# A four-layer graph network on one core: slot scatters moved into the joint stage, and a layer's update moved to TensorE and ScalarE

## The chip, the cores and the metric

The kernel runs on one core of a Trainium2 chip. The metric is the device time of one execution in microseconds. The program is one launch with a list of instructions for each engine: TensorE (PE), VectorE (DVE), ScalarE (ACT), GpSimd (POOL) and SyncE (SP, which only issues DMAs). The engines meet through semaphores that are written by hand.

## The reference

50,000 nodes with 128 features, 25,000 edges sorted by destination. Four layers follow one another, each as `x = layernorm(x + layer(x))`:

```python
x = _layernorm(x + _L0_gnn_ref(...))   # attention over hp = x @ W_fc.T, 8 heads; out[dst] = sum(alpha * hp[src]) + bias
x = _layernorm(x + _L1_gnn_ref(...))   # attention with W_src, W_dst; (sum @ W_out + b_out + x), normalised, * gamma + beta
x = _layernorm(x + _L2_gnn_ref(...))   # three rounds of x = x + sigmoid(gat_conv(x))
x = _layernorm(x + _L3_gnn_ref(...))   # edge network with two products, summed by source
```

All sums over edges are segment sums by destination (by source in the last). A node without edges gets only the bias and the node's own terms in each layer, so its whole way through the first three layers doesn't depend on other nodes.

## The kernel before

The edges are laid out as slots: 128 partitions by J = 196 columns, a column being a place in each partition's run of edges. ET = 4 columns make a group, so there are EG = 49 edge groups. The nodes come in 49 groups of 128 x 8 rows.

**Joint stage.** One loop written out by hand (`straight`: in step s each part works on group s minus its lag) does two things at once. For all nodes it computes what they become with no edges, through three layers (`node_a1` to `node_x3`), and stores the rows of each layer in DRAM (`t1`, `t2`, `t3`, `acc`). For the edges it gathers the source and the destination rows of x (`edge_rows`, eight indirect DMAs a step, issued by GpSimd), forms the products `h0` and the scores `S`. Each layer norm of a node group has its statistics on VectorE (`node_stats`, `node_stats4`) and its root on GpSimd (`node_root`: add epsilon, power of -0.5, and with a mean: negate it and multiply by the root). There are four roots a step, three of them with a mean.

**Slot table.** `slot_of_node` in DRAM says for each node in which slot its last edge stands. It is written by 196 indirect DMAs of GpSimd, one a column (`scatter_slot`): 49 of them one a step in the joint stage (`early_scatter`), 147 after it. Then 196 look-ups (`look_up`) read it for the source of each edge into `gsrc`.

**First layer's sums and update.** Beside those, VectorE does the softmax (`softmax(0)`), loads the products back (`h0` into `H`), weighs and scans them (`scan_messages`) and runs the update (`slot_update(0)`) over the 49 edge groups: `aggregate` adds what crosses from another partition (line 702), weighs by 1/sum (708), adds the destination's row of x (714) and the bias (715) and takes the statistics (595, 598). `out0` takes the reciprocal of ScalarE's square root (`sqrt0`, 1276) and scales (602). SyncE loads the rows ahead (2032) and stores the results (2036) into the slot rows of `t1`.

**Second layer.** GpSimd starts to gather from `t1` with `gsrc` when the look-ups and the stores of `t1` have landed. This stage is not changed.

Each engine's order is the order in which its block is written; `hold` waits for a semaphore. `Chain` counts an engine's own instructions: `inc` counts, `link` counts and waits for the instruction's end.

## Time and profile before

| | us |
|---|---|
| median of three runs | 4836.19 |
| lowest and highest | 4814.24, 4856.51 |
| profiled execution, own time | 4829.92 |
| its span | 4828.2 |
| TensorE, VectorE, ScalarE, GpSimd busy in the span | 2434.2, 3225.0, 2055.9, 3534.9 |

No engine is busy for more than 73% of the span, and the stages have different limits. So the profile is read by stretch, and in each stretch one looks for the engine that doesn't wait. DMA-issuing instructions of GpSimd that go through an index are counted as busy, with a short gap ("issue") ahead of each.

### The profile page before, as it was taken

To read this page: it belongs to the slowest core of one execution; us is meant where nothing else is said; L and a number is where in the kernel's file an instruction comes from. 1 tells how busy PE (TensorE), PEld (TensorE's weight loads), DVE (VectorE), ACT (ScalarE), POOL (GpSimd) and SP (SyncE) were. 2 spreads that over 40 slices of the span, in tenths; PEclk is the share of its full clock that TensorE was granted. 3 is DMA by queue.
4 is the path that set the end of the run, shared out by engine and by line. 5 is a ranking of instruction groups with operands and counts; after the bars stand their busy time and mean duration, and the time that the engine had idled before them with its cause. 6 is when DMAs were issued, how large, how long until landed. Compare 5 with 4: busy or idle time off the path is not lost. (4 is left out here: it accounts for less than half of the span.)

```text
span 4828.2 us, 65933 instructions
## 1 busy us (share of the span) xinstructions
PE 2434.2 (50%) x14491; PEld 1940.3 (40%) x14491; DVE 3225.0 (67%) x11814; ACT 2055.9 (43%) x5047; POOL 3534.9 (73%) x3621
## 2 busy tenths in 40 slices
PE   2888888888900004742664554440000058988900
PEld 1777777767700004741553443440000035555500
DVE  5888888888659886789775776765444444445444
ACT  2777777777700002321664443442222222222266
POOL 5888888888577777732776776768777777777654
PEclk9999999999955557976997666665555579999955
DMA  2455545545541223310333774554333334444366
GB/s 88 157 193 197 187 174 193 197 180 179 195 127 33 83 83 89 94 47 22 110 111 113 219 230 152 184 170 130 112 110 114 102 92 85 83 87 88 66 221 208
DMA packets 342925, 640.15 MB, mean 133 GB/s; under 512 B 62657, under 2 KB 173870, under 8 KB 342700
## 3 DMA queue, kind: packets, MB, share of 16 engines
q1 hardware_dynamic: 244384, 498.82, 30.3%
q0 software_dynamic: 91296, 113.23, 11.1%
q10 hardware_dynamic: 7020, 25.60, 1.4%
q8 instruction: 80, 1.31, 0.1%
q14 instruction: 145, 1.19, 0.1%
HBM read 292.56 MB, written 348.92 MB: 133 GB/s over the span
## 5 line engine op out<-in xcount | busy, mean ns | idle before, releaser
L1878 POOL DMA_INDIRECT work<-t,gsrc x588 | 641.5, 1091 | 181.2 <-issue 170.7
L1119 ACT ACTIVATE work<-ps 128x512 f32<-128x512 f32 (+4 forms) x1017 | 511.3, 540 | 610.4 <-PE ps L1418 214.0
L1766 POOL DMA_INDIRECT work<-t,gsrc x392 | 405.8, 1035 | 119.5 <-issue 119.2
L1969 POOL DMA_INDIRECT acc<-work,idx_add x196 | 311.1, 1587 | 130.5 <-ACT work L1119 76.9
L1418 PE MATMUL ps<-wext,H 128*128 128x130 f32 x2352 | 378.2, 303 | 0.0
L1418 PEld LDWEIGHTS ps<-wext,H 128*128 128x128 f32 x2352 | 366.4, 218 | 25.1 <-issue 17.6
L1794 POOL TENSOR_TENSOR rs<-rs,half 128x8 f32<-128x8 f32 x196 | 360.4, 1839 | 16.3
L911 DVE TENSOR_TENSOR S<-work,S 128x7 f32<-128x7 f32 x84 | 14.1, 167 | 479.9 <-DMA work<-t,gsrc 479.9
L1654 PE MATMUL ps<-ident,colv 128*1 128x128 f32 x3 | 1.0, 339 | 610.7 <-DVE colv L1003 610.7
L1913 POOL DMA_INDIRECT acc<-work,dscat x196 | 253.6, 1294 | 70.3 <-issue 70.3
L1294 ACT ACTIVATE work<-work,B 128x128 f32<-128x128 f32 x588 | 190.2, 391 | 266.0 <-DVE work L955 263.1
L1418 PE MATMUL ps<-H,wext 128*128 128x512 f32 x588 | 279.8, 598 | 9.6 <-ACT H L1119 9.6
L1783 POOL DMA_INDIRECT slot_of_node<-slot_i,dscat x196 | 232.2, 1184 | 62.5 <-issue 62.5
L1766 POOL DMA_INDIRECT work<-in_x,src_i x196 | 225.8, 1152 | 64.0 <-issue 64.0
L1253 ACT ACTIVATE work<-ps 128x390 f32<-128x390 f32 (+1 forms) x441 | 182.3, 467 | 209.1 <-DMA t<-work 198.6
L1766 POOL DMA_INDIRECT gsrc<-slot_of_node,src_i x196 | 217.4, 1109 | 64.5 <-issue 63.1
L1766 POOL DMA_INDIRECT work<-in_x,dstc x196 | 212.8, 1086 | 53.4 <-issue 53.4
L1418 PE MATMUL ps<-wext,work 128*128 128x130 f32 x1180 | 248.3, 365 | 1.4 <-ACT work L1119 1.4
L1654 PEld LDWEIGHTS ps<-ident,colv 128*1 128x1 f32 x3 | 0.2, 79 | 611.3 <-DVE colv L1003 611.3
L764 DVE BATCH_NORM_STATS2 st<-H 128x6 f32<-128x128 f32 x1176 | 241.8, 278 | 5.0
L1287 ACT ACTIVATE F<-F 128x21 f32<-128x21 f32 x84 | 18.7, 222 | 530.0 <-DVE F L922 530.0
L1442 PE MATMUL ps<-ident,work 128*128 128x128 f32 x196 | 31.8, 286 | 420.2 <-DMA work<-t,gsrc 374.5
(337 smaller groups left out, 8832.1 us busy)
## 6 DMA issues: line engine op xcount, KB each, us to landing
t<-work SPq DMA_DIRECT2D x144, 520.0 KB
t<-H SPq DMA_DIRECT2D x96, 512.0 KB, 4.0
work<-t SPq DMA_DIRECT2D x84, 455.0 KB, 5.2
work<-t SPq DMA_DIRECT2D x147, 256.0 KB
sums_now<-work SPq DMA_DIRECT2D x84, 448.0 KB, 2.6
t<-work SPq DMA_DIRECT2D x56, 455.0 KB, 3.2
H<-in_x SPq DMA_DIRECT2D x48, 512.0 KB
acc<-H SPq DMA_DIRECT2D x48, 512.0 KB, 5.0
```

The lines of the kernel that those rows point to most:

```text
L764: last = v.bn_stats(st[:, which, i, :], src_of(i))
L1119: a.activation(to, of, ACT.Copy).then_inc(sem_, 1)
L1253: a.activation(drow[:, n % 4, 3 * k:3 * k + w, :], PS[2 + k][:, 0:w * EXT].rearrange("p (j e) -> p j e", e=EXT), ACT.Copy, scale=2.0).then ...
L1294: last = a.activation(gate[:, b, r, :], gate[:, b, r, :], ACT.Tanh, scale=l_inv[:, lo + r:lo + r + 1])
L1418: return t.matmul(to, w, m, start=start, stop=stop)
L1442: t.transpose(PS[b][:, i * P:(i + 1) * P], hbuf[:, slot, i, :], ident[:])
L1766: q.indirect_dma_start(out=to, out_offset=None, in_=table, in_offset=bass.IndirectOffsetOnAxis(ap=rows_, axis=0)).then_inc(sem_, 16)
L1783: q.indirect_dma_start(out=slot_of_node[:, :], out_offset=bass.IndirectOffsetOnAxis(ap=dscat[:, j:j + 1], axis=0), in_=slot_i[:, j:j + 1], ...
L1794: c.inc(q.tensor_tensor(root_of, root_of, half[:], ALU.pow))
L1878: q.indirect_dma_start(out=got[:, n % 3, i, :], out_offset=None, in_=t2[k - 2][:, :], in_offset=bass.IndirectOffsetOnAxis(ap=gsrc[:, lo + ...
L1913: q.indirect_dma_start(out=acc[:, :], out_offset=bass.IndirectOffsetOnAxis(ap=dscat[:, lo + i:lo + i + 1], axis=0), in_=x3o[:, b, i, :], i ...
L1969: q.indirect_dma_start(out=acc[:, :], out_offset=bass.IndirectOffsetOnAxis(ap=idx_add[:, g % 2, i:i + 1], axis=0), in_=bufb[:, g % 2, i, : ...
```

## The change

In the joint stage all 196 slot scatters are issued, four a step, at three places of the step; the loop after the stage has nothing left (`range(EG * EARLY, J)` is empty). The addition of epsilon and the negation of the mean move from GpSimd's `node_root` to VectorE, behind each group of statistics (`prepare_root`: the negated mean into `nmr`, epsilon added in place). `node_root` keeps the power and the last multiplication.

In the first layer's update TensorE adds the terms in PSUM, in one of four banks (PS[2] to PS[5]) by turns: `rows0` puts the bias (a sixth row of `b3`, as a bf16 product) and the destination's row of x (an f32 product with the identity) into the bank one step ahead, `sum0` adds VectorE's weighted sum (another f32 product). VectorE takes the statistics from PSUM (`stats0`), then the reciprocal and the negated mean times root (`root0`). ScalarE scales out of PSUM into the buffer to be stored (`scale0`). The loops are unrolled four times instead of twice, and a store follows its load by three steps instead of two. The lines of other names shift by 4 to 31 places.

```diff
@@ -454,12 +458,12 @@
...
 
         MV = ET + 11
-        AGG = [4 + 1 + 2 + 2 * ET, ET + 1]
-        XO = [ET + 1, 1]
...
@@ -695,40 +699,35 @@
...
-                    if k == 0:
-                        hold(dve, s_cl[k][b], r * CLD[k] + CLD[k])
...
-                        hold(dve, s_wt, g - 1)
+                    if not first:
+                        hold(dve, (s_x0s, s_wt)[k], g - 1)
                     hg = H[:, bass.ds(g * ET, ET), 0:D]
...
-                    if k == 0:
-                        c.sync()
-                        c.link(v.tensor_tensor(to, to, bufa[:, b, 0:ET, :], ALU.add))
-                        c.inc(v.tensor_tensor(to, to, bc(bias_bc[:], ET), ALU.add))
-                        stats(c, lambda i: bufc[:, b * ET + i, :], ET, 0, b)
                     c.finish()
 
-                def stored_before(g, b, r, first):
-                    if not first:
...
+                def stats0(g, b, r, first, slot):
+                    c = Chain(dve, s_x0v)
+                    c.start(g, 2 * ET)
+                    hold(dve, s_x0s, g + 1)
+                    stats(c, lambda i: PS[2 + slot][:, i * D:(i + 1) * D], ET, 0, b)
+                    c.finish()
+
+                def root0(g, b, r, first):
+                    c = Chain(dve, s_x0r)
+                    c.start(g, 2)
                     hold(dve, s_rc[0], g + 1)
                     c.link(v.reciprocal(rs[:, 0, b, 0:ET], rs[:, 0, b, 0:ET]))
-                    stored_before(g, b, r, first)
-                    scale(c, lambda i: bufc[:, b * ET + i, :], lambda i: bufb[:, b, i, :], ET, 0, b)
+                    c.inc(v.scalar_tensor_tensor(nmr[:, b, 0:ET], mvs[:, 0, b, 0:ET, 0], -1.0, rs[:, 0, b, 0:ET],
+                                                 ALU.mult, ALU.mult))
                     c.finish()
-
 
                 def y1(g, b, r, first):
...
@@ -750,28 +749,36 @@
...
-                skewed(dve, {0: [(aggregate, 0), (out0, 1)],
-                             1: [(aggregate, 0), (y1, 1), (z1, 2)]}[k])
+                if k == 0:
+                    skewed(dve, [(by_two(aggregate), 0), (by_two(stats0, True), 1), (by_two(root0), 2)], 4)
+                else:
+                    skewed(dve, [(aggregate, 0), (y1, 1), (z1, 2)])
...
             dv = Chain(dve, s_dv)
 
-            def node_stats(src_of, which, b):
+            def prepare_root(last, which, b, at_):
+                dv.link(last)
+                if at_ is not None:
+                    dv.inc(v.tensor_scalar(nmr[:, at_ + b, :], mvs[:, which, b, :, 0], -1.0, None, ALU.mult))
+                dv.inc(v.tensor_scalar(mvs[:, which, b, :, 1], mvs[:, which, b, :, 1], LN_EPS, None, ALU.add))
+
+            def node_stats(src_of, which, b, at_=None):
                 dv.sync()
                 for i in range(NT):
                     last = v.bn_stats(st[:, which, i, :], src_of(i))
                 dv.link(last)
                 for i in range(NT):
                     last = v.bn_aggr(mvs[:, which, b, i, :], st[:, which, i, :])
-                dv.inc(last)
+                prepare_root(last, which, b, at_)
 
             def node_a1(g, b, r, first):
...
@@ -1270,11 +1277,20 @@
...
             def sqrt0(g, b, r, first):
-                hold(act, s_agg[0], g * AGG[0] + AGG[0])
+                hold(act, s_x0v, g * (2 * ET) + 2 * ET)
                 if not first:
-                    hold(act, s_xo[0], g * XO[0] - XO[0])
+                    hold(act, s_xo[0], g - 1)
                 a.activation(rs[:, 0, b, 0:ET], mvs[:, 0, b, 0:ET, 1], ACT.Sqrt, bias=eps[:, 0:1]).then_inc(s_rc[0], 1)
-            groups(act, sqrt0)
+
+            def scale0(g, b, r, first, slot):
+                hold(act, s_x0r, g * 2 + 2)
+                if not first:
+                    hold(act, s_cs[0][b], r * 16)
+                for i in range(ET):
+                    last = a.activation(bufb[:, b, i, :], PS[2 + slot][:, i * D:(i + 1) * D], ACT.Identity,
+                                        scale=rs[:, 0, b, i:i + 1], bias=nmr[:, b, i:i + 1])
+                last.then_inc(s_xo[0], 1)
+            skewed(act, [(by_two(sqrt0), 1), (by_two(scale0, True), 2)], 4)
             for q in range(2):
...
@@ -1432,6 +1448,18 @@
...
+            def rows0(g, b, r, first, slot):
+                hold(pe, s_cl[0][b], r * CLD[0] + CLD[0])
+                if not (isinstance(g, int) and g < 4):
+                    hold(pe, s_xo[0], g - 3)
+                bank = PS[2 + slot][:, :]
+                mm(bank, ones3[:], b3[:, 5, 0:D].unsqueeze(1).broadcast_to([P, ET, D]), stop=False)
+                mm(bank, ident[:], bufa[:, b, 0:ET, :], start=False, stop=False).then_inc(s_x0a, 1)
+
+            def sum0(g, b, r, first, slot):
+                hold(pe, s_agg[0], g * AGG[0] + AGG[0])
+                mm(PS[2 + slot][:, :], ident[:], bufc[:, b * ET:(b + 1) * ET, :], start=False).then_inc(s_x0s, 1)
+
...
@@ -1787,25 +1816,27 @@
...
                 def body(g, b, r, first):
                     c = Chain(pool, s_rd[which])
-                    c.start(g, 4 if with_mean else 2)
-                    root_of, var, mean = rs[:, which, b, :], mvs[:, which, b, :, 1], mvs[:, which, b, :, 0]
+                    c.start(g, 2 if with_mean else 1)
+                    root_of = rs[:, which, b, :]
                     pool.wait_ge(s_dv, mark[ready, g])
-                    c.link(q.tensor_scalar(root_of, var, LN_EPS, None, ALU.add))
-                    c.inc(q.tensor_tensor(root_of, root_of, half[:], ALU.pow))
+                    c.inc(q.tensor_tensor(root_of, mvs[:, which, b, :, 1], half[:], ALU.pow))
                     if with_mean:
-                        c.inc(q.tensor_scalar(nmr[:, at_ + b, :], mean, -1.0, None, ALU.mult))
                         c.sync()
                         c.inc(q.tensor_tensor(nmr[:, at_ + b, :], nmr[:, at_ + b, :], root_of, ALU.mult))
                     c.finish()
                 return body
 
-            def early_scatter(g, b, r, first):
-                scatter_slot(g)
+            EARLY = 4
+
+            def early_scatter(n):
+                def body(g, b, r, first):
+                    scatter_slot(g * EARLY + n)
+                return body
 
             pool.wait_ge(s_slots, 16)
-            straight([(node_root(1, "a2", False, 0), 2), (edge_rows(0), 0), (node_root(0, "a1", True, 4), 1), (edge_rows(1), 0), (edge_rows(2), 0),
-                      (node_root(2, "a3", True, 2), 2), (node_root(3, "st", True, 0), 4), (edge_rows(3), 0), (early_scatter, 0)])
-            for j in range(EG, J):
+            straight([(node_root(1, "a2", False, 0), 2), (edge_rows(0), 0), (early_scatter(0), 0), (node_root(0, "a1", True, 4), 1), (edge_rows(1), 0), (edge_rows(2), 0), (early_scatter(1), 0),
+                      (node_root(2, "a3", True, 2), 2), (node_root(3, "st", True, 0), 4), (edge_rows(3), 0), (early_scatter(2), 0), (early_scatter(3), 0)])
+            for j in range(EG * EARLY, J):
                 scatter_slot(j)
 
             def look_up(g, b, r, first):
@@ -2028,7 +2060,7 @@
...
-                            hold(sp, s_agg[k], (g - 1) * AGG[k])
+                            hold(sp, s_x0a, g - 1)
...
@@ -2038,7 +2070,7 @@
...
-                skewed(sp, {0: [(load_, 0), (store, 2)],
+                skewed(sp, {0: [(load_, 0), (store, 3)],
                             1: [(load_, 0), (store, 4), (store_rows, 7)]}[k])
...
```

GpSimd in the joint stage, from the gathers behind the root of `node_a1` to the end of a step. Line 1766 is a gather of x, 1783 the slot scatter, 1793 to 1798 a root. Before:

```order
L1766 DMA work<-in_x,src_i 128x128 x2
L1766 DMA work<-in_x,dstc 128x128 x2
L1793 TENSOR_SCALAR rs<-mvs 128x8
L1794 TENSOR_TENSOR rs<-rs,half 128x8
L1796 TENSOR_SCALAR nmr<-mvs 128x8
L1798 TENSOR_TENSOR nmr<-nmr,rs 128x8
L1793 TENSOR_SCALAR rs<-mvs 128x8
L1794 TENSOR_TENSOR rs<-rs,half 128x8
L1796 TENSOR_SCALAR nmr<-mvs 128x8
L1798 TENSOR_TENSOR nmr<-nmr,rs 128x8
L1766 DMA work<-in_x,dstc 128x128 x2
L1783 DMA slot_of_node<-slot_i,dscat 50176x1
```

The same part in the changed kernel (1795 gather, 1812 scatter, 1822 the power, 1825 the multiplication):

```order
L1795 DMA work<-in_x,src_i 128x128 x2
L1795 DMA work<-in_x,dstc 128x128 x2
L1812 DMA slot_of_node<-slot_i,dscat 50176x1
L1822 TENSOR_TENSOR rs<-mvs,half 128x8
L1825 TENSOR_TENSOR nmr<-nmr,rs 128x8
L1822 TENSOR_TENSOR rs<-mvs,half 128x8
L1825 TENSOR_TENSOR nmr<-nmr,rs 128x8
L1795 DMA work<-in_x,dstc 128x128 x2
L1812 DMA slot_of_node<-slot_i,dscat 50176x1 x2
```

Of the eight instructions of two roots four are left, and there are three scatters here instead of one; the fourth stands between the first source gathers and the root of `node_a1`.

VectorE in the first layer's update, one step of those ahead of the loop. Before (702 correction, 708 weighting, 714 and 715 additions, 595 and 598 statistics, 727 reciprocal, 602 scaling):

```order
L727 RECIPROCAL rs<-rs 128x4
L602 TENSOR_SCALAR work<-work,mvs,rs 128x128 x4
L702 SCALAR_TENSOR_TENSOR H<-Cf,firstm,H 128x128 x4
L708 TENSOR_TENSOR work<-H,B 128x512
L714 TENSOR_TENSOR work<-work 128x512
L715 TENSOR_TENSOR work<-work,bias_bc 128x512
L595 BN_STATS st<-work 128x6 x4
L598 BN_AGGR mvs<-st 128x2 x4
```

In the changed kernel (704 correction, 710 weighting, 599 and 602 statistics from PSUM, 727 reciprocal, 728 negated mean times root):

```order
L727 RECIPROCAL rs<-rs 128x4
L728 SCALAR_TENSOR_TENSOR nmr<-mvs,rs 128x4
L704 SCALAR_TENSOR_TENSOR H<-Cf,firstm,H 128x128 x4
L710 TENSOR_TENSOR work<-H,B 128x512
L599 BN_STATS st<-ps 128x6 x4
L602 BN_AGGR mvs<-st 128x2 x4
```

The two additions and the four scalings are gone, one small instruction has come.

TensorE at the end of the first layer's softmax, where it had nothing to do until the second layer. Before:

```order
L1465 MATMUL ps<-ident,colv 8x128
L1467 MATMUL ps<-ident,rowc 128x8
L1418 MATMUL ps<-H,left 128x128
L1418 MATMUL ps<-F,left 128x8
L1442 MATMUL ps<-ident,work 128x128 x4
L1444 MATMUL ps<-ident,work 128x128 x4
```

In the changed kernel (1434 is the helper of every product; `b` is the row of the bias, `work` a buffer of rows, x2 the two f32 products):

```order
L1434 MATMUL ps<-H,left 128x128
L1434 MATMUL ps<-F,left 128x8
L1434 MATMUL ps<-b,ones 128x512
L1434 MATMUL ps<-work,ident 128x512 x2
L1434 MATMUL ps<-b,ones 128x512
L1434 MATMUL ps<-work,ident 128x512 x2
```

A bf16 product and two f32 products of 512 columns have come for each of the 49 groups.

## Rows read from the trace of the kernel before

**Rows 1.** Busy time by stretch: joint stage, scatter tail, look-ups beside the first layer's update

```profile
100.00:1280.00 1180.00, 1015.38 (x6712) 852.68 (x6713) 977.51 (x3892) 875.57 (x2036) 1007.40 (x1061) 0.93 0.52 185
1337.00:1557.00 220.00, 2.28 (x8) 1.45 (x8) 157.62 (x335) 9.05 (x18) 171.01 (x149) 0.50 0.29 81
1557.00:1839.00 282.00, 0.00 (x0) 0.00 (x0) 233.41 (x842) 12.48 (x42) 217.25 (x197) 0.50 0.26 81
```

**Rows 2.** Waits in the joint stage: who for whom, total us, times, longest

```profile
PE ps L1418 <- ACT work L1253: 161.9, 45, 6.4
...
DVE H L809 <- ACT H L1242: 85.9, 78, 5.1
...
POOL rs L1793 <- DVE mvs L767: 10.9, 6, 6.0
```

**Rows 3.** GpSimd's groups in the joint stage (busy, mean ns, idle before)

```profile
L1794 POOL TENSOR_TENSOR rs<-rs,half 128x8 f32<-128x8 f32 x185 | 338.3, 1829 | 15.4
...
L1793 POOL TENSOR_SCALAR rs<-mvs 128x8 f32<-128x8 f32 x186 | 80.9, 435 | 25.5 <-DVE mvs L767 10.9 <-DVE mvs L828 3.3
...
L1783 POOL DMA_INDIRECT slot_of_node<-slot_i,dscat x46 | 58.7, 1277 | 14.0 <-issue 14.0
L1796 POOL TENSOR_SCALAR nmr<-mvs 128x8 f32<-128x8 f32 x139 | 47.2, 340 | 12.1
```

**Rows 4.** GpSimd's order of time, inside one joint step

```profile
807.63 1.99 POOL L1766 DMA_INDIRECT work<-in_x,src_i  x1 [0.17 <-issue]
...
813.45 0.24 POOL L1793 TENSOR_SCALAR rs<-mvs 128x8 f32<-128x8 f32 x1
813.77 1.68 POOL L1794 TENSOR_TENSOR rs<-rs,half 128x8 f32<-128x8 f32 x1
```

**Rows 5.** ScalarE: four scaled moves out of PSUM

```profile
820.78 1.50 ACT L1263 ACTIVATE H<-ps,nmr,rs 128x128 f32<-128x128 f32 x4
```

**Rows 6.** GpSimd's order of time: tail scatter; first gather of the next stage

```profile
1374.27 0.97 POOL L1783 DMA_INDIRECT slot_of_node<-slot_i,dscat  x1 [0.30 <-issue]
...
1838.68 0.94 POOL L1766 DMA_INDIRECT work<-t,gdst  x1 [1.70 <-DMA gsrc<-slot_of_node,src_i]
```

**Rows 7.** VectorE: softmax begins; first and last aggregation of the update

```profile
1331.07 1.76 DVE L613 TENSOR_TENSOR S<-S,lew 128x1568 f32<-128x1568 f32 x1
...
1514.51 1.14 DVE L702 SCALAR_TENSOR_TENSOR H<-Cf,firstm,H 128x128 f32<-128x128 f32 x4
...
1819.09 1.13 DVE L702 SCALAR_TENSOR_TENSOR H<-Cf,firstm,H 128x128 f32<-128x128 f32 x4
```

**Rows 8.** VectorE: one step of the update inside its loop

```profile
1607.29 1.14 DVE L702 SCALAR_TENSOR_TENSOR H<-Cf,firstm,H 128x128 f32 x4
1608.61 0.69 DVE L708 TENSOR_TENSOR work<-H,B 128x512 f32 x1 [0.18 <-DVE H L702]
1609.40 0.69 DVE L714 TENSOR_TENSOR work<-work 128x512 f32<-128x512 f32 x1
...
1610.99 0.87 DVE L595 BATCH_NORM_STATS2 st<-work 128x6 f32<-128x128 f32 x4
1611.96 0.38 DVE L598 BATCH_NORM_AGGREGATE mvs<-st 128x2 f32<-128x6 f32 x4
1612.26 0.14 DVE L727 RECIPROCAL rs<-rs 128x4 f32<-128x4 f32 x1
1612.58 1.11 DVE L602 TENSOR_SCALAR work<-work,mvs,rs 128x128 f32<-128x128 f32 x4 [0.18 <-DVE rs L727]
```

**Rows 9.** SyncE: first load of the next stage, behind the last store

```profile
1828.24 28.20 SPq L2101 DMA_DIRECT2D work<-t  x6
```

**Rows 10.** TensorE at 1.2 GHz: bf16 row, then an f32 product (two records)

```profile
2272.77 0.63 PE L1418 MATMUL ps<-b,ones 128*128 128x512 bf16 x1
2273.20 1.92 PE L1418 MATMUL ps<-work,ident 128*128 128x512 f32 x2
2274.90 1.26 PE L1418 MATMUL ps<-wout,work 128*128 128x128 f32 x8
```

More of the change, by code:

```diff
@@ L92, in hold, with by_two @@
         eng.nop(nofuse=True)
-def by_two(part):
+def by_two(part, with_slot=False):
     def body(g, slot, r, first):
-        part(g, slot % 2, r * 2 + slot // 2, isinstance(g, int) and g < 2)
+        part(g, slot % 2, r * 2 + slot // 2, isinstance(g, int) and g < 2, *([slot] if with_slot else []))
     return body
@@ L229, in build @@
         wext = sb("wext", [P, 3, EXT])
-        b3 = sb("b3", [P, 5, EXT], bf16)
+        b3 = sb("b3", [P, 6, EXT], bf16)
         w31a = sb("w31a", [P, 2 * D])
@@ L415, in build @@
         s_rc2 = sem("s_slot_rstd_second")
+        s_x0s = sem("s_slot_x0_summed")
+        s_x0a = sem("s_slot_x0_rows_added")
+        s_x0v = sem("s_slot_x0_stats")
+        s_x0r = sem("s_slot_x0_rstd")
         s_ys = sem("s_slot_y_scaled")
@@ L456, in build @@
         MV = ET + 11
-        AGG = [4 + 1 + 2 + 2 * ET, ET + 1]
-        XO = [ET + 1, 1]
+        AGG = [ET + 1, ET + 1]
+        XO = [1, 1]
         Z1 = 2 + 2 * ET
@@ L461, in build @@
         block = ctx.enter_context(nc.Block())
-        N_LOADS = 27
+        N_LOADS = 28
         heads = [HEADS, HEADS]
@@ L703, in aggregate @@
                     c.sync()
-                    if not first and k == 1:
-                        hold(dve, s_wt, g - 1)
+                    if not first:
+                        hold(dve, (s_x0s, s_wt)[k], g - 1)
                     hg = H[:, bass.ds(g * ET, ET), 0:D]
@@ L785, in node_a3 @@
             def node_a3(g, b, r, first):
-                dve.wait_ge(s_rd[1], g * 2 + 2)
+                dve.wait_ge(s_rd[1], g + 1)
                 for i in range(NT):
@@ L828, in node_stats4 @@
                     last = v.bn_aggr(mvs[:, 3, b, i, :], st[:, 3, i, :])
-                dv.inc(last)
+                prepare_root(last, 3, b, 0)
                 mark["st", g] = dv.n
@@ L1208, in node_x1 @@
             def node_x1(g, b, r, first):
-                act.wait_ge(s_rd[0], g * 4 + 4)
+                act.wait_ge(s_rd[0], g * 2 + 2)
                 if g >= 2:
@@ L1218, in node_x2 @@
             def node_x2(g, b, r, first):
-                act.wait_ge(s_rd[2], g * 4 + 4)
+                act.wait_ge(s_rd[2], g * 2 + 2)
                 if g >= 2:
@@ L1258, in node_x3 @@
             def node_x3(g, b, r, first):
-                act.wait_ge(s_rd[3], g * 4 + 4)
+                act.wait_ge(s_rd[3], g * 2 + 2)
                 if g >= 2:
@@ L1619, in _ @@
             pe.wait_ge(s_sv[0], EG)
+            skewed(pe, [(by_two(sum0, True), 1), (by_two(rows0, True), 0)], 4)
             skewed(pe, [(turn_rows, 0), (project, 1)], 4)
@@ L2007, in _ @@
             load(brow[:, 4, 0:D], b32.unsqueeze(0).broadcast_to([3, D]))
+            load(brow[:, 5, 0:D], bias0.unsqueeze(0).broadcast_to([3, D]))
             load(kfn[0:P - 1, 0:1], dst[1:P, 0:1], slow=True)
@@ L2094, in _ @@
             all_of(s_cs[0], 16)
-            sp.wait_ge(s_agg[0], EG * AGG[0])
+            sp.wait_ge(s_x0s, EG)
             def load_raw(k, table):
```

12 lines of the change are left out of this document (4 added, 8 removed).

## The prediction

> **What bounds the kernel now.** I read the profile in three steps: the busy time by stretch, to find which stage the change touches and how long it is; the waits inside each of those stretches, to see which engine waits for nothing; and the order of time on that engine, for the price of one of its instructions. The rest of the program, from the second layer's gathers on, is not touched and is taken as it is.
>
> The joint stage runs 49 node groups beside 49 edge groups. In the stretch from 100 to 1280 us GpSimd issued 46 slot scatters, one a step, so a step takes 1180 / 46 = 25.65 us [rows 1, 3]. GpSimd is busy for 1007 us of the 1180 [rows 1]. It also has a gap of some 0.30 us ahead of each DMA that it issues (14.0 us before 46 scatters [rows 3]), and it issues nine a step, which makes another 2.7 us a step or 124 us. Busy time and gaps together are 1131 of 1180 us, and its waits for another engine come to 10.9 + 3.3 us [rows 2, 3]. The other engines do wait: VectorE 85.9 us on one line alone, TensorE 161.9 us on one line [rows 2], and VectorE is busy for only 977 us [rows 1]. So GpSimd's own list of instructions sets the step, and the others follow it with some 4 us of slack each.
>
> After the joint stage two paths run side by side until the second layer's first gather at 1838.68 [rows 6]. One is GpSimd's: 147 scatters in some 220 us, then 196 look-ups in some 282 us [rows 1]. The other is VectorE's: softmax from 1331.07, the wait for the edge rows and the scans up to 1514.51, then the first layer's update, 49 steps of which the last begins at 1819.09 [rows 7]; its last store is out at 1828.24 [rows 9]. GpSimd is last, by about 9 us: a store landing by some 1829 would have let the gather begin then. The two paths are almost of one length, so shortening one alone would bring 9 us. This change shortens both, and pays for it in the joint stage.
>
> **Joint stage: scatters in, roots' small steps out.** Per step GpSimd loses four additions of epsilon and three negations of the mean. In the profile these cost (80.9 + 25.5 - 14.2) / 46 = 2.00 us and (47.2 + 12.1) / 46 = 1.29 us a step, together 3.3 us, stretched [rows 3]. At their shortest an addition takes 0.32 us from its start to the next start [rows 4], and seven of those are 2.3 us. It gains three scatters. Stretched, as in the joint stage, one is 1.277 + 0.30 = 1.58 us [rows 3], so three are 4.7 us; at their shortest, as in the tail, 0.97 + 0.30 = 1.27 us [rows 6], so 3.8 us. Short against short gives +1.5 us a step, stretched against stretched +1.4; crossing them gives bounds of +0.5 and +2.5. I take +1.4, since both like-for-like sums agree. Over 45 steady steps that is +63 us (22 to 112). In the first four steps most roots are not there yet, so that little is taken away against 3.8 us added: +8 us more. Joint stage: **+71 us** (30 to 120).
>
> The additions and negations come to VectorE, seven instructions of 128x8 and a wait for the statistics ahead of each group of them. The nearest row is a reciprocal of 128x4, which takes 0.14 us and 0.32 us up to an instruction that waits for it [rows 8]; the seven are bounded by 0 and 7 x 0.32 = 2.2 us a step, and I take 1. VectorE's slack of 4.4 us a step (1180 - 977, over 46) covers that, and if it did not, every microsecond would lengthen the step. GpSimd's power now follows VectorE's two small instructions directly; it runs one to three steps behind its statistics, so a delay of 1 us there is not seen.
>
> A rule of the skill speaks for a better price. Rows first: GpSimd's powers take 1829 ns on average against 1.68 us when alone, its additions 435 against 0.24 us [rows 3, 4], so VectorE's work does stretch them. The Trainium skill, SBUF — State Buffer, Who interferes with whom, says that a VectorE instruction with two SBUF inputs holds up a GpSimd instruction that reads SBUF, but not one that only writes it. By that rule the added scatters would be stretched little and the removed arithmetic would take its stretch with it, and the sum would lie near the low bound. The profile does not bear out the first half: scatters are stretched too, 1277 ns against 0.97 us [rows 3, 6].
>
> **Tail scatters: gone.** The 147 scatters between 1337 and 1557 are all issued by then. GpSimd's path from the end of the joint stage to the gather becomes the look-ups alone, some 282 us [rows 1]. The last step's four scatters fall in the drain of the joint stage, where GpSimd waits for the last node groups.
>
> **First layer's update: four adds and scales leave VectorE.** From 1514.51 to 1819.09 a step takes 304.6 / 48 = 6.35 us [rows 7], and there VectorE waits for no one: its instructions stand end to end [rows 8]. Of a step it keeps the four corrections (1.32 us from start to start), the weighting (0.79), the statistics (0.97), their aggregation (0.30) and the reciprocal (0.32) [rows 8]. It loses the two additions of 128x512 (1609.40 to 1610.99, 1.59 us) and the four scalings (about 1.03 us) and gains one multiplication of 128x4, taken as 0.3 us like the reciprocal. That sums to 4.0 us. Reading the statistics from PSUM has no row in this stage; it is taken at the same 0.97. Bounds: 3.8 if the semaphore waits overlap, 4.4 as worked out under TensorE below. Gain per step 2.35 us, over 48 steps **-113 us** (-94 to -122).
>
> What must hide the moved work: ScalarE takes four scaled moves out of PSUM, 1.50 us [rows 5], beside its square root, together under 2 us of 4. TensorE takes a bf16 product of 512 columns and two f32 ones. Four banks let the rows be added one step ahead, and VectorE asks for the sum a whole aggregation (2.1 us) after its weighting, so only TensorE's total counts. The granted clock is 0.50 throughout that stretch, that is 1.2 GHz, TensorE having been idle [rows 1]. At that level the bf16 product takes 0.43 us from start to start and an f32 one (two records) 1.70 [rows 10]: 0.43 + 2 x 1.70 = 3.8 us, plus two semaphore waits. That just fits under 4.0. SyncE now stores a step later and loads behind that store; the load has nearly two steps until it is needed. Without that cover each missed microsecond costs 48.
>
> **The seam.** After the change VectorE's path is the late one: 183 us to the update, 48 x 4.0 us, a drain of 8.5 us instead of 7 through TensorE and ScalarE. That is some 387 us against GpSimd's 282, so GpSimd's lateness of 9 us goes: **-9 us**, and **+2 us** for the longer drain. The sixth bias row costs about 1 us in the setup, one more load and wider copies: **+1 us**. After the gather begins, nothing changes.
>
> **Sum.** 71 - 113 - 9 + 2 + 1 = -48 us. The profiled execution's own time is 4829.9 us (a span of 4828.2 and 1.7 around it), 6.3 below the median of the three runs, 4836.2. That makes 4782 us, 1.0% less. A difference of about 1% is what a measurement of this kernel can tell from no change, so this forecast stands right on that edge.
>
> **Rivals.**
> (A) TensorE becomes the bound in the update. For it: clock 0.50 and 3.8 us of product time against VectorE's 4.0; two waits of 0.2 to 0.3 us make 4.4. Then the update gains only 1.95 x 48 = 94 us, and the time is 4801 us. Against it: TensorE would then be busy nearly without a pause, and the joint stage, where it is busy for 86% of the time, has a granted clock of 0.93 [rows 1]. The Trainium skill, TensorE: Matmul & The Clock Gate, What's actually happening, says the same in its words: the clock is halved after idleness and full after sustained work. By that rule the stage would start slow and then speed up, and the trace agrees with both ends (0.50 idle, 0.93 busy). Chance 0.15.
> (B) The stretch leaves with the arithmetic: GpSimd loses 3.3 us and gains 3.8, the low bound of +0.5 a step. Joint stage +30 instead of +71, time 4741 us. For it: the powers and additions are stretched wherever VectorE is busy [rows 3, 4]; against it: the scatters are too. Chance 0.2. The rule of the Trainium skill weighed above, SBUF — State Buffer, Who interferes with whom, leads to this case.
> (C) The scatters are dearer than the tail says, and the kernel is **slower**. One mechanism: in the joint stage a DMA issued right behind a root is held up, as in 1.99 us of busy time and 0.30 of gap [rows 4], and two of the four scatters now stand next to roots or behind another scatter. If all three added ones cost 2.3 us and the removed ones only 2.3 in all, a step grows by 4.6 us, 45 steps by 207, and with the fill the time is 4829.9 + 215 - 119 = 4926 us. It decides from a growth of 119 / 45 = 2.6 us a step on, just above my upper bound. Chance 0.1.
> (D) The change does not do what it says to the joint stage: something other than GpSimd's list sets the step, its slack swallows the scatters, and the step stays at 25.65. Then only the gains are left: 4711 us. Speaking against it are GpSimd's 14 us of waiting in 1180. Chance 0.05.
> The forecast itself, everything within its bounds, has 0.5.
>
> **Range and chances.** The bounds of the forecast alone: joint 30 and 120, update -122 and -94 give 4732 to 4850. Taken together the ends are unlikely; the range 4738 to 4842 takes in the forecast, (A) and (B) and leaves out most of (C) and (D). More than 1% faster means below 4782: half of the forecast's cases, all of (B) and (D): 0.25 + 0.2 + 0.05 = 0.50. Within 1%: the other half, less a little of its tail, and (A): 0.40. Slower by over 1%: (C), 0.10.
>
> **What the changed profile would show.** Right: joint steps of 27.0 us (26.2 to 28.1) with GpSimd still waiting for almost nothing; no scatter after the joint stage; look-ups over 100 us before the last update step; update steps of 4.0 us with VectorE end to end. The gather then begins some 388 us after softmax does, instead of 507.6. Wrong: update steps above 4.3 us with VectorE waiting for TensorE at a clock of 0.50 (A); a joint step below 26.5 with shorter powers on GpSimd (B); scatters of 2 us and more (C); a joint step unchanged (D). What I can't price is the new order itself: the roots stand at other places against VectorE's large additions, and their stretch may fall either way.

## The result and the profile after

| | before | after |
|---|---|---|
| median, us (runs) | 4833.27 (4) | 4712.58 (4) |
| lowest and highest | 4814.24, 4856.51 | 4706.8, 4720.0 |
| profiled execution, own time | 4829.92 | 4706.8 |
| its span | 4828.2 | 4705.1 |

The ratio is 0.9749, 95% interval 0.9704 to 0.9794: 2.5% faster, or 121 us, where 48 us and a range down to 4738 had been predicted. A second measurement gave 0.9748 (0.9722 to 0.9773).

Busy time by stretch of the kernel after, in the order PE, PEld, DVE, ACT, POOL, then the granted clock, DMA share and GB/s: the joint stage, the softmax and scans, and the second part of the update.

```profile
100.00:1280.00 1180.00, 1010.82 (x6647) 848.50 (x6646) 1028.05 (x4197) 867.87 (x2016) 1009.31 (x877) 0.91 0.52 184
1343.00:1526.00 183.00, 4.60 (x11) 2.10 (x11) 123.86 (x201) 6.97 (x11) 142.94 (x124) 0.51 0.31 84
1600.00:1708.00 108.00, 64.05 (x139) 23.32 (x140) 89.69 (x417) 49.04 (x137) 17.80 (x18) 0.94 0.41 134
```

The joint stage looks as before [rows 1]: GpSimd is busy for 1009 us of 1180, as against 1007, though what it does is different. VectorE gained 50 us of work. TensorE, idle beside the update before at a granted clock of 0.50, now has 0.94 there.

GpSimd's groups in the joint stage of the kernel after (busy, mean ns, idle before), which answer to [rows 3]:

```profile
L1822 POOL TENSOR_TENSOR rs<-mvs,half 128x8 f32<-128x8 f32 x186 | 335.5, 1804 | 7.6 <-DVE mvs L766 6.7
L1812 POOL DMA_INDIRECT slot_of_node<-slot_i,dscat x185 | 215.5, 1165 | 56.4 <-issue 56.4
L1795 POOL DMA_INDIRECT work<-in_x,src_i x184 | 199.9, 1086 | 46.3 <-issue 46.0
L1795 POOL DMA_INDIRECT work<-in_x,dstc x184 | 197.7, 1075 | 49.6 <-issue 49.6
L1825 POOL TENSOR_TENSOR nmr<-nmr,rs 128x8 f32<-128x8 f32 x138 | 63.4, 460 | 11.1
```

As many roots (186) were computed in these 1180 us as before (185), and 185 scatters in place of 46. The additions and negations are gone from the list. The only wait for another engine is one of 6.7 us, at the end of the stage. From step to step in the steady part the joint stage takes 25.45 us; the same count gives 25.46 before (the 25.65 of the prediction divided the window by the scatters that fell into it). Which steps are taken as the first and the last moves such a mean by up to 0.05 us, so differences between kernels are read to 0.1 us.

VectorE in the kernel after: the start of softmax, the first correction, one whole step of the update and the start of its last one, which answer to [rows 7, 8].

```profile
1342.86 1.79 DVE L617 TENSOR_TENSOR S<-S,lew 128x1568 f32<-128x1568 f32 x1 [0.19 <-issue]
...
1526.74 0.35 DVE L704 SCALAR_TENSOR_TENSOR H<-Cf,firstm,H 128x128 f32<-128x128 f32 x1
...
1606.96 1.14 DVE L704 SCALAR_TENSOR_TENSOR H<-Cf,firstm,H 128x128 f32 x4
1608.35 0.69 DVE L710 TENSOR_TENSOR work<-H,B 128x512 f32 x1 [0.24 <-DVE H L704]
1608.95 0.89 DVE L599 BATCH_NORM_STATS2 st<-ps 128x6 f32<-128x128 f32 x4
1609.94 0.38 DVE L602 BATCH_NORM_AGGREGATE mvs<-st 128x2 f32<-128x6 f32 x4
1610.24 0.15 DVE L727 RECIPROCAL rs<-rs 128x4 f32<-128x4 f32 x1
1610.50 0.16 DVE L728 SCALAR_TENSOR_TENSOR nmr<-mvs,rs 128x4 f32<-128x4 f32 x1
1610.74 1.14 DVE L704 SCALAR_TENSOR_TENSOR H<-Cf,firstm,H 128x128 f32 x4
...
1708.34 0.88 DVE L704 SCALAR_TENSOR_TENSOR H<-Cf,firstm,H 128x128 f32<-128x128 f32 x3
```

A step of the update is 1610.74 - 1606.96 = 3.78 us; over the whole, (1708.34 - 1526.74) / 48 = 3.78 too. Nothing in it waits for TensorE. Then GpSimd, last look-up and first gather of the second layer [rows 6]:

```profile
1622.04 0.94 POOL L1795 DMA_INDIRECT gsrc<-slot_of_node,src_i  x1 [0.30 <-issue]
1719.64 0.94 POOL L1795 DMA_INDIRECT work<-t,gdst  x1 [96.66 <-DMA t<-work]
```

GpSimd now stands for 96.7 us until VectorE's path has stored its rows. Softmax begins 11.8 us later than before (1342.86 against 1331.07), the time from there to the gather is 376.8 us instead of 507.6 (-130.8), and what follows the gather is 2985.5 instead of 2989.5 (-4, not attributed; that stretch differs by more than this between executions). The sum is the difference of the spans, -123.1.

### The profile page after: what moved, and what is told of

Its sections match the earlier page's. It is cut to its first block and busy times, and to the rows that moved or that the text cites. A ratio compares the mean times of both kernels' runs of the same rounds, so it can differ in the third digit from the quotient of the medians.

```text
span 4705.1 us, 66324 instructions
## 1 busy us (share of the span) xinstructions
PE 2555.2 (54%) x14736; PEld 1986.1 (42%) x14736; DVE 3172.1 (67%) x11912; ACT 2131.2 (45%) x5243; POOL 3357.7 (71%) x3278
## 3 DMA queue, kind: packets, MB, share of 16 engines
q14 instruction: 145, 1.19, 0.1%
## 5 line engine op out<-in xcount | busy, mean ns | idle before, releaser
L1822 POOL TENSOR_TENSOR rs<-mvs,half 128x8 f32<-128x8 f32 x196 | 352.8, 1800 | 58.8 <-DVE mvs L766 57.8
L1795 POOL DMA_INDIRECT work<-in_x,src_i x196 | 211.9, 1081 | 66.5 <-issue 66.2
L1434 PE MATMUL ps<-b,ones 128*128 128x390 bf16 (+2 forms) x415 | 163.6, 394 | 168.7 <-ACT sdt L1126 84.9
L1664 PE MATMUL ps<-ident,H 128*128 128x128 f32 x392 | 96.0, 420 | 286.9 <-DVE H L992 286.8
```

Of the source, the lines that this page charges most:

```text
L1434: return t.matmul(to, w, m, start=start, stop=stop)
L1664: last = t.transpose(PS[q][:, (r - i) * P:(r - i + 1) * P], H[:, lo + r, 0:D], ident[:])
L1795: q.indirect_dma_start(out=to, out_offset=None, in_=table, in_offset=bass.IndirectOffsetOnAxis(ap=rows_, axis=0)).then_inc(sem_, 16)
L1822: c.inc(q.tensor_tensor(root_of, mvs[:, which, b, :, 1], half[:], ALU.pow))
```

## The experiments

The theory tested is that GpSimd's list of instructions sets the joint step, so that the step stayed where it was only because what was taken off that list happened to be worth what was put on it. The rival is that something else held the step at 25.4 us, rival (D) of the prediction. Steps below are means over the steady steps, from the starts of GpSimd's gathers. e1, e2, e7, e8 and e9 were executed once each, so of them the steps and the durations of instructions are compared and not the times.

**The two edits of the joint stage, each alone.** Both keep the new update.

```diff
 e1: one scatter a step, roots prepared on VectorE
-            EARLY = 4
+            EARLY = 1
 (the three other early_scatter entries leave the straight list)
```

> The changed kernel with one scatter a step (at the end of the step, as before) and 147 behind the joint stage; the roots' additions and negations stay on VectorE. Theory L (GpSimd's own list sets the joint step, before and after, and the stretch of the removed arithmetic left with it): the step falls from 25.5 us by up to three scatters, until VectorE (22.2 us busy a step) or TensorE (21.9) is the bound, so to 22 to 24 us; the joint stage ends 70 to 150 us earlier than in the changed kernel, but 147 scatters of 1.4 us and the look-ups then outlast VectorE's path by about 108 us; time 4670 to 4750 us. Theory O (another loop sets 25.5 us, and GpSimd's stretch is its slack): the step stays at 25.3 to 25.6 us and the time is about 4820 us.

```diff
 e2: four scatters a step, the old roots
-                prepare_root(last, which, b, at_)
+                dv.inc(last)
...
+                    c.link(q.tensor_scalar(root_of, var, LN_EPS, None, ALU.add))
+                    c.inc(q.tensor_tensor(root_of, root_of, half[:], ALU.pow))
+                        c.inc(q.tensor_scalar(nmr[:, at_ + b, :], mean, -1.0, None, ALU.mult))
```

> The changed kernel with GpSimd's old roots (additions and negations back on GpSimd), four scatters a step. Theory L: the removed arithmetic was worth 3.4 us a step with its stretch, so the step is 28.5 to 29 us, the joint stage 140 to 160 us longer than in the changed kernel, time 4850 to 4875 us. Theory O: GpSimd's list has room, the step stays below 27.3 us, time below 4800 us.

e1 took 4698.5 us with a step of 23.38, within what was expected. e2 took 4895.8 us with a step of 29.23, above both of its ranges (4875 us and 29). The step moves both ways, so nothing else held it: rival (D) falls, although its time (4711) was the one measured. Three scatters alone cost 29.23 - 25.45 = 3.8 us a step, 1.26 each (25.45 is the step of e3 below, with the old roots and one scatter). Taking the small steps off GpSimd gives back 29.23 - 25.41 = 3.8 us. At one scatter it gives only 25.45 - 23.38 = 2.1. Busy times of e1, then GpSimd's wait for VectorE in it, from 200 to 1100 us:

```profile
200.00:1100.00 900.00, 816.82 (x5577) 683.24 (x5576) 843.96 (x3509) 719.58 (x1692) 734.46 (x616) 0.96 0.57 205
```

```profile
POOL rs L1822 <- DVE mvs L766: 63.8, 74, 1.9
```

GpSimd waits 74 times for VectorE's prepared variance, 63.8 us in 900 or 1.7 us a step, which is what the 2.1 lacks to 3.8. VectorE is busy for 844 of 900 us, 94%, with 21.9 us of work a step. So it is the next bound, or close to it: it still waited for ScalarE and TensorE for 37 us in these 900.

**The two halves of the change, each alone.** e3 has the joint stage and the tail of before and the new update; e4 the new joint stage and the old update.

```diff
 e3: the changed kernel with
-            EARLY = 4
+            EARLY = 1
 and the old roots, as in e2
```

> The kernel before with the first layer's update in PSUM alone; joint stage and scatters as before. Both theories of the joint stage: step 25.5 us. If GpSimd's tail of scatters and look-ups is the late path, as the chain of the kernel before says by 9 us, VectorE's shorter update is not seen: update steps of 3.8 us with the clock at 0.9, GpSimd's gather at the same time as before or up to 5 us earlier, time 4820 to 4840 us, ratio 0.995 to 1.002. If the two paths' lengths were misread, up to 4720 us.

```diff
 e4: the kernel before with
+                prepare_root(last, which, b, at_)
 the new node_root, EARLY = 4 and four early_scatter entries
```

> The kernel before with the joint stage of the changed kernel alone (four scatters a step, roots prepared on VectorE), the first layer's update as before. Softmax begins about 10 to 12 us later than before, VectorE's 498 us path is now the late one and GpSimd's 9 us of lateness go: the gather begins 0 to 5 us later than before; time 4825 to 4842 us. With e3 this shows whether either half pays alone (sum of the two parts about 0, both together 121 us).

| | median, us | ratio (95%) | softmax | first gather |
|---|---|---|---|---|
| e3, update only | 4790.3 | 0.9905 (0.9873 to 0.9937) | 1336.3 | 1813.4 |
| e4, joint stage only | 4824.5 | 0.9978 (0.9959 to 0.9998) | 1339.6 | 1838.3 |
| both | 4712.6 | 0.9749 (0.9704 to 0.9794) | 1342.9 | 1719.6 |

Alone the halves bring about 46 and 11 us, together 121; the 11 are barely clear of nothing (the interval ends at 0.9998). The two paths behind the softmax are parallel, and each half shortens one of them. In e4 the gather came 0.4 us earlier than before, where 0 to 5 us later was expected. GpSimd stands there for most of the update until the rows are stored:

```profile
1838.26 0.94 POOL L1772 DMA_INDIRECT work<-t,gdst  x1 [216.91 <-DMA t<-work]
```

In e3 I had expected the gather 5 us earlier at most, since GpSimd's scatters and look-ups stayed as they were. It came 25 us earlier. The look-ups themselves had become shorter: 968 ns on average against 1110, over the same 195 look-ups 28 us. Two additions and four scalings a step have left VectorE beside them (and TensorE and ScalarE have work there), but that is not the whole of it. Here are the look-ups between 1560 and 1620 us, where VectorE runs the update in all three kernels: the kernel before, e4, which has the same old update, and e3. The last line is e3 from 1710 to 1811 us, where its update is over and VectorE has nothing to do.

```profile
L1766 POOL DMA_INDIRECT gsrc<-slot_of_node,src_i x43 | 47.8, 1113 | 13.1 <-issue 13.1
L1772 POOL DMA_INDIRECT gsrc<-slot_of_node,src_i x47 | 46.4, 988 | 14.3 <-issue 14.0 <-DMA t<-work 0.3
L1792 POOL DMA_INDIRECT gsrc<-slot_of_node,src_i x47 | 46.8, 996 | 15.4 <-issue 14.0 <-DMA slot_of_node<-slot_i,dscat 1.4
L1792 POOL DMA_INDIRECT gsrc<-slot_of_node,src_i x82 | 77.3, 943 | 25.0 <-issue 25.0
```

Two things made the 28 us. Of e3's look-ups 82 stood beside an idle VectorE and took 943 ns each, since the update ended 115 us earlier. The others took 996 instead of 1113 ns beside an update with two additions fewer. That those two additions caused it is not shown: in e4 all of them were there, and the look-ups took 988 ns. The instructions were the same as before, only their starts stood otherwise to each other. So what a VectorE instruction costs GpSimd depends on where they meet, and that led to the next run.

**What stretches GpSimd.** e7 is e2 with four of VectorE's five instructions of 128x1024 that read two SBUF tiles replaced by statistics that read one:

```diff
-                dv.inc(v.tensor_tensor(dx[:, u], dx[:, u], bc(bias_bc[:], NT), ALU.add))
+                dv.inc(read_only(dx[:, u]))
...
-                dv.link(v.tensor_tensor(dy[:, b], dy[:, b], bc(gam_bc[:], NT), ALU.mult))
-                dv.link(v.tensor_tensor(dy[:, b], dy[:, b], dx1[:, b], ALU.add))
-                dv.inc(v.tensor_tensor(dy[:, b], dy[:, b], bc(bet_bc[:], NT), ALU.add))
+                dv.link(read_only(dy[:, b]))        (three times; read_only is two
+                                                     bn_stats of 128x512 each)
```

> On the kernel with four scatters and the old roots (joint step 29.2, GpSimd never waiting), four of VectorE's five additions or products of 128x1024 per step, which read two SBUF tiles, give way to statistics of equal length (two of 512 columns, about 1.2 us a pair) that read one; bias, gamma, residual and beta of the node update are left out. Theory S (the two-input instructions hold GpSimd's arithmetic up): powers fall from 1977 ns towards 1.75 us, additions from 310 towards 260 ns, and the step to 27.0 to 28.2 us; scatters and gathers change by less than 0.1 us each. Rival T (anything that VectorE does stretches GpSimd alike, or the stretch is GpSimd's own): powers stay above 1.93 us and the step within 0.4 of 29.2.

e7 took 4805.7 us, with a step of 27.27 us against 29.23. GpSimd waited for no other engine in either, and VectorE's replaced work had become slightly longer (two of 684 ns for one of 1225). GpSimd's groups, e2 and then e7:

```profile
L1820 POOL TENSOR_TENSOR rs<-rs,half 128x8 f32<-128x8 f32 x123 | 243.1, 1977 | 10.2
L1809 POOL DMA_INDIRECT slot_of_node<-slot_i,dscat x124 | 144.4, 1165 | 37.8 <-issue 37.8
...
L1819 POOL TENSOR_SCALAR rs<-mvs 128x8 f32<-128x8 f32 x123 | 38.1, 310 | 7.4
```

```profile
L1826 POOL TENSOR_TENSOR rs<-rs,half 128x8 f32<-128x8 f32 x132 | 228.6, 1732 | 11.0
L1815 POOL DMA_INDIRECT slot_of_node<-slot_i,dscat x132 | 137.8, 1044 | 40.2 <-issue 40.2
...
L1825 POOL TENSOR_SCALAR rs<-mvs 128x8 f32<-128x8 f32 x132 | 42.3, 320 | 8.0
```

The powers fell from 1977 to 1732 ns, the scatters from 1165 to 1044, more than the 0.1 us expected; the small additions, also expected to fall, did not (310, 320). The theory that the two-input instructions stretch GpSimd stands, and its rival falls. The powers fell in the two later pairs as well, from 1797 to 1739 (the changed kernel and e8 below) and from 1847 to 1690 (e3 and e9 below). The one scatter of a step did not in the last pair: 1252 ns in e3, 1376 in e9. One place shows the effect by itself. In e2, GpSimd and then VectorE:

```profile
602.92 1.40 POOL L1809 DMA_INDIRECT slot_of_node<-slot_i,dscat  x1 [0.31 <-issue]
604.33 0.46 POOL L1819 TENSOR_SCALAR rs<-mvs 128x8 f32<-128x8 f32 x1
604.87 2.62 POOL L1820 TENSOR_TENSOR rs<-rs,half 128x8 f32<-128x8 f32 x1
```

```profile
602.20 1.22 DVE L795 TENSOR_TENSOR H<-H,gam_bc 128x1024 f32<-128x1024 f32 x1
603.46 1.22 DVE L796 TENSOR_TENSOR H<-H 128x1024 f32<-128x1024 f32 x1
604.72 1.23 DVE L797 TENSOR_TENSOR H<-H,bet_bc 128x1024 f32<-128x1024 f32 x1
```

and the same place of e7, where VectorE had one-input statistics from 619.44 to 623.37:

```profile
620.16 1.02 POOL L1815 DMA_INDIRECT slot_of_node<-slot_i,dscat  x1 [0.30 <-issue]
621.19 0.28 POOL L1825 TENSOR_SCALAR rs<-mvs 128x8 f32<-128x8 f32 x1
621.56 1.68 POOL L1826 TENSOR_TENSOR rs<-rs,half 128x8 f32<-128x8 f32 x1
```

Scatter, addition and power together took 4.6 us beside the product and the two additions, and 3.1 beside the statistics. The rule that the prediction took from the Trainium skill (SBUF — State Buffer, Who interferes with whom) is borne out for GpSimd's arithmetic by this. GpSimd's indirect DMAs are held up too, and a place of the kernel after shows it most plainly. VectorE multiplies there eight times over 128x3136, two SBUF tiles each; GpSimd issues look-ups, the first and the last of eight shown:

```profile
1425.69 26.79 DVE L673 TENSOR_TENSOR H<-H,S 128x3136 f32<-128x3136 f32 x8 [53.48 <-DMA H<-h]
```

```profile
1426.93 3.03 POOL L1795 DMA_INDIRECT gsrc<-slot_of_node,src_i  x1 [0.30 <-issue]
...
1450.27 3.03 POOL L1795 DMA_INDIRECT gsrc<-slot_of_node,src_i  x1 [0.31 <-issue]
```

Each of the eight takes 3.03 us instead of 0.94, and they start 3.33 us apart, as the products do (26.79 / 8 = 3.35). In the kernel before, eight scatters stand beside the same products, the first of 3.89 us and seven of 3.03.

**The prices with less of that stretch.** Some two-input instructions of VectorE stay in these kernels. e8 is the changed kernel with the same replacement, e9 the one-scatter kernel with the old roots and the same replacement.

> The changed kernel (four scatters, roots prepared on VectorE) with the same four two-input instructions replaced by statistics that read one tile; bias, gamma, residual and beta of the node update are left out. With the old roots this step was 27.28 us, and its additions and negations filled 2.84 us of it there. Theory S1 (moving the small steps takes away what they occupy and no more, so that the 3.8 us seen with the two-input instructions was mostly their stretch): step 24.2 to 24.7 us. Rival S2 (the removal is worth 3.8 us whatever VectorE does, since each small instruction also costs the ones beside it): 23.3 to 23.7 us. VectorE's own list is 23.5 us here, so a step of 23.5 would leave S2 standing only as a lower bound.

> Old roots, one scatter a step, 147 in the tail, and the same four two-input instructions replaced; the same parts of the computation are left out. Beside the kernel with four scatters (27.28 us) it prices three scatters where VectorE disturbs less. Theory S: a scatter then costs what it costs in the tail or less, 1.15 to 1.27 us, step 23.5 to 23.85. Rival: scatters in among the roots cost more than 1.3 us each, step below 23.4.

The joint step in us, from seven kernels:

| | old roots, 1 scatter | old roots, 4 | roots on VectorE, 1 | roots on VectorE, 4 |
|---|---|---|---|---|
| two-input instructions | 25.45 (e3) | 29.23 (e2) | 23.38 (e1) | 25.41 (after, second run) |
| one-input in their place | 23.69 (e9) | 27.27 (e7) | | 24.16 (e8) |

e8 took 4637.9 us, e9 4734.7. With less stretch the small steps are worth 27.27 - 24.16 = 3.1 us, with it 3.8. That is at the edge of what the first theory for e8 gave (24.2) and far from its rival (23.7), and GpSimd waits for VectorE for only 1.3 us in 900 there, so about 0.7 us of the removal's worth was stretch that left with it. A scatter costs (27.27 - 23.69) / 3 = 1.19 us there. That is a lower bound, since in e9 GpSimd also waited for VectorE's statistics, 27.9 us in 900. With those waits taken out of the step it is up to 1.4. So e9 does not decide between its theory (up to 1.27) and its rival (above 1.3).

**Fewer scatters a step.** As the scatters cost 1.26 us each in the joint stage while GpSimd then stands for 97 us, some belong behind the stage. VectorE's path is 377 us there, GpSimd's look-ups took 277 beside it (1344.9 to 1622) and 251 in e3.

```diff
 e5: three a step (one at each place)   e6: two (second and last place)
-            EARLY = 4                  -            EARLY = 4
+            EARLY = 3                  +            EARLY = 2
```

> The changed kernel as it is, beside the next two on one chip, so that they can be set against it. The first measurement gave 0.975 of the kernel before; the same is expected, 0.970 to 0.980, and a joint step of 25.4 to 25.5 us.

> Three scatters a step instead of four, 49 left for the tail. Theory L (GpSimd's list sets the joint step, a scatter on it costs 1.26 us): the step goes from 25.4 to 24.2 us, softmax begins 45 x 1.26 = 57 us earlier, at 1284 to 1292; the tail's 49 scatters (73 us) and the look-ups (255) end 330 us later, still before VectorE's 377 us of scans and update, so nothing of the gain is given back: 4650 to 4665 us, 1.1% below the changed kernel. Rival M (VectorE, busy 22.9 of the 25.4 us, already holds the step at four scatters): the step stays above 25 us and the time within 10 us of the changed kernel.

> Two scatters a step, 98 left for the tail. Theory L, with VectorE as the second bound seen at one scatter (23.38 us): the step is 23.4 to 23.9, softmax begins near 1255 to 1265. GpSimd's path is now 98 x 1.48 = 145 us of scatters and 255 of look-ups, about 403 us against VectorE's 377: the gather begins some 26 us later after softmax than with three. Time 4650 to 4670, level with three scatters within 10 us. Rival: the tail's scatters and look-ups are hidden whatever their number, then 4625 to 4640.

| on one chip | median, us | ratio to before (95%) | joint step | softmax | first gather |
|---|---|---|---|---|---|
| four a step (the change) | 4714.2 | 0.9748 (0.9722 to 0.9773) | 25.41 | 1341.1 | 1718.3 |
| three (e5) | 4663.6 | 0.9639 (0.9612 to 0.9665) | 24.50 | 1295.3 | 1672.4 |
| two (e6) | 4674.6 | 0.9668 (0.9639 to 0.9697) | 23.81 | 1257.0 | 1682.7 |

Three a step beat both kernels: 1.1% below the change, 3.6% below before. The fourth scatter cost 0.9 us a step, less than the 1.2 expected, so the softmax starts 3 us later than the range said. With the roots on VectorE each scatter less saves less: the step goes 25.41, 24.50, 23.81 and 23.38 (e1) for four, three, two and one. GpSimd's waits for VectorE grow meanwhile: none, 11.3, 26.6 and 63.8 us in 900. Between three and two the times do not decide: 11 us lie between the medians, and the lowest and highest of e5 (4646.8, 4681.8) enclose most of e6 (4665.6, 4685.7). The seam shows what differs. The first gather of e5, then that of e6:

```profile
1672.36 0.94 POOL L1795 DMA_INDIRECT work<-t,gdst  x1 [25.11 <-DMA t<-work]
```

```profile
1682.66 0.94 POOL L1795 DMA_INDIRECT work<-t,gdst  x1 [1.68 <-DMA gsrc<-slot_of_node,src_i]
```

In e5 GpSimd still waits 25 us for the stored rows; in e6 the rows wait for its last look-up, and the 38 us won at the softmax turn into a gather 10 us later. GpSimd's path took 425.7 us there, not 403. Most of the difference is one look-up, the first, shown with VectorE's scans of two SBUF tiles each beside it:

```profile
1409.10 16.45 POOL L1795 DMA_INDIRECT gsrc<-slot_of_node,src_i  x1 [1.41 <-DMA slot_of_node<-slot_i,dscat]
1404.48 20.23 DVE L678 TENSOR_TENSOR_SCAN H<-cont,H 128x196 f32 x44
```

It ends 0.8 us after the scans do (1404.48 + 20.23 = 1424.71). Why this one stood through all of them, while look-ups and scatters beside scans in other places take 1.07 us, no run shows. At 0.95 us instead of 16.45 the gather would begin at about 1667 us (an estimate), 5 us ahead of e5's. So two a step were not better here, but that they can't be is not shown.

## Why the prediction was wrong, by its steps

- **GpSimd's list bounds the joint stage: right.** e1 and e2 moved the step by -2.1 and +3.8 us.
- **Joint stage +71: this is the step that failed.** It came out at +11.8 with the setup: 2.2 up to the first gather (the sum had 1), 10.0 in the first four steps (the sum had 8), and -0.4 in all the rest. The term "+1.4 a step" measured 0.0, below the low bound of +0.5 too. It was a sum of two parts, scatters in and small steps out, and put everything that stays on GpSimd's list at nothing. These are the other groups of the kernel before, from 100 to 1280 us, beside [rows 3]:

```profile
L1766 POOL DMA_INDIRECT work<-in_x,src_i x182 | 211.4, 1162 | 44.3 <-issue 44.3
L1766 POOL DMA_INDIRECT work<-in_x,dstc x184 | 199.8, 1086 | 49.8 <-issue 49.8
L1798 POOL TENSOR_TENSOR nmr<-nmr,rs 128x8 f32<-128x8 f32 x139 | 72.3, 520 | 11.6
```

  Busy time and the gap ahead, divided by the 46.4 steps of the window, go as follows. The scatters rise from 1.6 to 5.9 us a step, +4.3 where the sum had 4.7. The additions and negations were 3.3, as in the sum. What stays fell by 1.0: powers -0.38, gathers -0.26, multiplications -0.20, waits for VectorE -0.16. So 4.3 - 3.3 - 1.0 = 0.0, and that it comes to just nothing is chance. Most of the miss, 1.0 of 1.4, is that missing term; the rest is that a scatter was priced at 1.58 us, the mean of the one scatter of a step that the trace showed, and an added one took 1.43. The runs with one edit each say the same from outside: the three scatters alone lengthened the step by 3.8 us, and taking the small steps away shortened it by 3.8, not 3.3, since the powers that stay were shortened too (8.37 to 7.65 us a step from start to start, e2 against after). The stretch went by where GpSimd's and VectorE's instructions met, not by the instruction, and both edits moved those places. Which meeting gave which part of the 1.0 us is not shown.
- **VectorE covers its seven small instructions: right.** It became busy for 50 us more in 1180, 1.1 us a step (predicted 1). But the cover was nearly used up: at 23.4 us a step GpSimd waits for it (e1).
- **Tail scatters gone, look-ups off the path: right.** They ended at 1623, 97 us ahead of the gather.
- **Update -113: right in mechanism, 10 us too small.** Steps of 3.78 us instead of 4.0 give -123. The weighting takes 0.60 us to the next start, not 0.79, as nothing of VectorE waits for it any more. The reciprocal and the small product take 0.26 and 0.24, not 0.32 and 0.3. The corrections take 1.39, not 1.32. Statistics out of PSUM cost what they cost out of SBUF (0.99 against 0.97).
- **Seam -9 and drain +2: right.** From the last correction to the gather it was 19.6 us and is 11.3, so -8.3 where -7 was predicted. The parts of the path that the prediction names there (183, 192 and 8.5) come to 384 and not to its 387; its sum does not use them.
- **(A) fell.** TensorE was not slow in the update. It was granted 0.94, that is 2.4 GHz nearly throughout, and was busy for 64.05 of 108 us, 2.2 us a step of 3.78, where 3.8 had been worked out from the row at 0.50. What the Trainium skill says of it (TensorE: Matmul & The Clock Gate, What's actually happening: full clock after sustained work) is what this trace shows once the products run.
- **(B) came nearest, but not by its own sum.** Stretch did leave GpSimd's list, more than (B) said: its step was +0.5, its time 4741. Its sign was a step below 26.5 us with shorter powers; they were shorter by little (1804 ns against 1829). It priced the added scatters at 1.27 us where they took 1.43, and had nothing for the gathers and multiplications that stay. I had turned the rule down on the ground that the scatters are stretched as well. They are (1.40 us beside additions, 1.02 without), but not at every place.
- **(C) fell:** scatters of 1.165 us busy on average; the longest of the changed kernel took 2.03 us. **(D) fell** in its mechanism and hit the time: a step that doesn't move is no evidence of a list that doesn't matter.

The range ended at 4738 because its lower end took the update's and the joint stage's favourable bounds as unlikely to meet. With nothing but the predicted fill for the joint stage and -123 for the update the same sum gives 4829.9 + 8 - 123 - 9 + 2 + 1 = 4709.

## What to carry to other kernels

When instructions are swapped on the list of an engine that another one holds up, give what stays on the list a term of its own, with a bound: its stretch changes as soon as the places move. A mean over one place of the step is no price for another place. Where two paths run side by side, count the whole length of each after the change, and leave on the shorter one as much work as it can hide: of the four scatters moved into the bounding stage one was too many. Ask of each step on the way what the next engine to bound it has left: here every scatter taken out again saved less than the one before. A low bound made of the best known price of each changed part is not the lowest that a sum can be, as long as the parts that stay can change too.

## What the runs showed that I had not expected

- GpSimd's gap ahead of an indirect DMA depends on what stands ahead of it. In the kernel after:

```profile
1263.09 0.20 POOL L1825 TENSOR_TENSOR nmr<-nmr,rs 128x8 f32<-128x8 f32 x1
1263.45 1.04 POOL L1795 DMA_INDIRECT work<-in_x,dstc  x1 [0.16 <-issue]
```

  Behind arithmetic it is 0.16 us here (0.16 to 0.20 elsewhere), behind another DMA 0.30. Arithmetic behind a DMA starts almost at once (in e7 above 620.16 + 1.02 = 621.18, and the addition starts at 621.19).
- The look-ups are held up by VectorE as well, by very different amounts: 943 ns beside an idle VectorE, 988 and 1113 beside the same update (e4 and before), 3.03 us beside the products of 128x3136, and 16.45 us once.
- TensorE was granted 0.94 while it was busy for 64 of 108 us. In the joint stages of all these kernels it was granted 0.86 to 0.96, being busy for 77 to 91% of the time.
- The unchanged rest of the program, from the first gather to the end, took between 2973 us (e3) and 3008 us (e5) in the profiled executions. That is about the spread of the times of one kernel (4814 to 4857 us before), and why a change of 1% needs several runs.
